# Local attention of a two-layer decoder: query projection and input transpose in other places of the step

### What is the reference?

```python
def _layer(x, wqkv, qs, ksc, wo, lg, lb, w1, b1, w2, b2):
    b, n, _ = x.shape
    h = shift_token(x)                      # second half of the features moved on by one token
    qkv = h @ wqkv
    q, k, v = jnp.split(qkv, 3, axis=-1)    # 512 columns each
    q, k, v = (to_heads(q), to_heads(k), to_heads(v))
    q = l2norm(q) * qs
    k = l2norm(k) * ksc
    q, k = rotary_xpos(q, k)
    o = local_attention(q, k, v)            # scores, band mask, softmax, mix
    o = o.transpose(0, 2, 1, 3).reshape(b, n, INNER)
    x = x + o @ wo
    ...                                     # gated MLP, another residual
```

### What does the change do?

Five orders are changed, and no instruction is added or left out. On POOL the copy of the next input (`XS`) goes ahead of the query addition. On PE the query projection of sequence k goes from the head of step k+1 to directly behind the scores of step k, and the transpose of the input goes from between the two sets of turned probabilities to ahead of the value projection. On ACT the query squares go ahead of the first exponential, and the shifted input is copied ahead of the values. On DVE the query rotation goes ahead of the residual addition, and the sums of the query squares ahead of the copy of the turned queries.

```diff
--- before.py
+++ after.py
@@ -1122,6 +1122,13 @@
                 kn = fields.QN[:, p, 1].rearrange("p (h d) -> p h d", h=LH)
                 pool.tensor_tensor(kn, kn, bcast(fields.RN[:, p, LH:2 * LH], 2, LD),
                                    ALU.mult).then_inc(s.k_norm.sem, 1)
+            if on[0]:
+                if self.previous is not None:
+
+                    pool.wait_ge(*s.added(1 - NG if isinstance(k, int) and k < G else 0))
+                pool.wait_ge(*s.x_turned(k - 1))
+                pool.tensor_copy(fields.XS[:, p, :], m.X[:, dyn(k, 1), :].rearrange("p a d -> p (a d)")
+                                 ).then_inc(s.xs_ready.sem, 1)
             if on[1]:
                 pool.wait_ge(*s.q_rot(a + 1))
                 pool.wait_ge(*s.q_turned(a - 1))
@@ -1131,13 +1138,6 @@
                 pool.wait_ge(*s.inverted(c + 1))
                 weights = fields.PR[:, 0].rearrange("p (c s) -> p c s", c=W)
                 pool.tensor_tensor(weights, weights, bcast(m.rs[:, 0:W], 2, S), ALU.mult).then_inc(s.scaled.sem, 1)
-            if on[0]:
-                if self.previous is not None:
-
-                    pool.wait_ge(*s.added(1 - NG if isinstance(k, int) and k < G else 0))
-                pool.wait_ge(*s.x_turned(k - 1))
-                pool.tensor_copy(fields.XS[:, p, :], m.X[:, dyn(k, 1), :].rearrange("p a d -> p (a d)")
-                                 ).then_inc(s.xs_ready.sem, 1)
             if on[1]:
                 pool.wait_ge(*s.k_rot(a + 1))
                 pool.wait_ge(*s.k_turned(a - 1))
@@ -1164,8 +1164,6 @@
             a, b, c, e, q = k - 1, k - 2, k - 3, k - 4, 1 - p
             if on[1]:
                 pe.wait_ge(*s.ht_ready(k))
-                pe.wait_ge(*s.q_rot(a))
-                project_to(0, 0, q, s.q_done)
                 pe.wait_ge(*s.k_rot(a))
                 project_to(1, 1, q, s.k_done)
             if on[4]:
@@ -1194,6 +1192,11 @@
                     last = pe.transpose(m.ps[7][:, i * S:(i + 1) * S], fields.QN[:, p, 1, i * S:(i + 1) * S],
                                         m.c("ident"))
                 last.then_inc(s.k_turned.sem, 1)
+            if on[0]:
+                pe.wait_ge(*s.xs_ready(k + 1))
+                pe.wait_ge(*s.q_rot(k))
+                pe.transpose(m.ps[0][:, 0:S], fields.XS[:, p, :], m.c("ident")).then_inc(s.x_turned.sem, 1)
+            if on[2]:
                 pe.wait_ge(*s.v_ready(b))
                 project_to(2, 2, p, s.v_done)
             if on[3]:
@@ -1201,10 +1204,6 @@
                 if on[2]:
                     pe.wait_ge(*s.k_ready(b + 1))
                 turn_probs(1)
-            if on[0]:
-                pe.wait_ge(*s.xs_ready(k + 1))
-                pe.wait_ge(*s.q_rot(k))
-                pe.transpose(m.ps[0][:, 0:S], fields.XS[:, p, :], m.c("ident")).then_inc(s.x_turned.sem, 1)
             if on[3]:
                 pe.wait_ge(*s.scaled(c + 1))
                 pe.wait_ge(*s.ot_ready(e + 1))
@@ -1223,6 +1222,10 @@
                                          fields.KT[rows, i, :], start=False, stop=i == W - 1,
                                          skip_group_check=True)
                 last.then_inc(s.scored.sem, 1)
+            if on[0]:
+                pe.wait_ge(*s.ht_ready(k + 1))
+                pe.wait_ge(*s.q_rot(k))
+                project_to(0, 0, p, s.q_done)
             if on[4]:
                 pe.wait_ge(*s.ot_ready(e + 1))
                 pe.wait_ge(*s.added(e))
@@ -1261,11 +1264,10 @@
 
         def step(k, p, on):
             a, b, c, e = k - 1, k - 2, k - 3, k - 4
-            if on[3]:
-                exp(c, 1 - p, 0)
             if on[1]:
                 squares(0, a, s.q_done, s.q_ss, s.q_sq)
             if on[3]:
+                exp(c, 1 - p, 0)
                 exp(c, 1 - p, 1)
             if on[2]:
                 act.wait_ge(*s.k_turned(b + 1))
@@ -1278,11 +1280,6 @@
                 act.wait_ge(*s.mixed(e + 1))
                 act.wait_ge(*s.projected(e))
                 act.activation(fields.OT[:, :], m.ps[6][:, :], ACT.Copy).then_inc(s.ot_ready.sem, 1)
-            if on[2]:
-                act.wait_ge(*s.v_done(b + 1))
-                act.wait_ge(*s.mixed(b - 1))
-                act.activation(fields.V[:, p, :, :], m.ps[2][:, :].rearrange("p (h d) -> p h d", h=LH),
-                               ACT.Copy).then_inc(s.v_ready.sem, 1)
             if on[0]:
                 act.wait_ge(*s.x_turned(k + 1))
                 act.wait_ge(*s.k_done(k - 1))
@@ -1290,6 +1287,11 @@
                 act.activation(fields.HT[0:64, p, :], m.ps[0][0:64, 0:S], ACT.Copy)
                 act.activation(fields.HT[64:128, p, 1:S], m.ps[0][64:128, 0:S - 1],
                                ACT.Copy).then_inc(s.ht_ready.sem, 1)
+            if on[2]:
+                act.wait_ge(*s.v_done(b + 1))
+                act.wait_ge(*s.mixed(b - 1))
+                act.activation(fields.V[:, p, :, :], m.ps[2][:, :].rearrange("p (h d) -> p h d", h=LH),
+                               ACT.Copy).then_inc(s.v_ready.sem, 1)
             if on[3]:
                 evacuate(c, 1)
                 evacuate(c, 0)
@@ -1333,20 +1335,20 @@
             if on[3]:
                 soft(c, 1 - p, 0)
                 soft(c, 1 - p, 1)
+            if on[1]:
+                rotate(0, a, s.q_sq, s.q_norm, s.q_rot)
             if on[5]:
                 dve.wait_ge(*s.projected(k - 4))
                 x = m.X[:, dyn(k - 5, 1), :].rearrange("p a d -> p (a d)")
                 dve.tensor_tensor(x, m.ps[3][:, 0:D], x, ALU.add).then_inc(s.added.sem, 1)
             if on[1]:
-                rotate(0, a, s.q_sq, s.q_norm, s.q_rot)
+                dve.wait_ge(*s.powered(a))
+                sums(0, s.q_ss)
             if on[2]:
                 dve.wait_ge(*s.q_turned(b + 1))
                 dve.wait_ge(*s.scored(b))
                 dve.tensor_copy(fields.QT[:, :, :].rearrange("p c s -> p (c s)"), m.ps[3][:, :]
                                 ).then_inc(s.q_ready.sem, 1)
-            if on[1]:
-                dve.wait_ge(*s.powered(a))
-                sums(0, s.q_ss)
             if on[3]:
                 dve.wait_ge(*s.exped(2 * c + 2))
                 dve.wait_ge(*s.scaled(c))
```

### What did one profiled run look like?

How to read it: one execution, slowest core, us unless ns; L and a number is a source line. 1 busy time by engine, 2 the same in 40 slices (tenths; PEclk the granted TensorE clock), 3 DMA queues, 4 the chain that set the end, 5 groups by cost and what they waited for, 6 DMA issues and landing times. The chain is left out here.

```text
span 3019.3 us, 70121 instructions
## 1 busy us (share of the span) xinstructions
PE 2439.9 (81%) x21664; PEld 1651.4 (55%) x21664; DVE 2083.6 (69%) x5041; ACT 1748.0 (58%) x3910; POOL 1918.1 (64%) x2241
## 2 busy tenths in 40 slices
PE   7879967878787888787799965589789989988983
PEld 4545644555554555553477753366456656656662
DVE  4765656777656777655677768778668776875876
ACT  4655565767625767621366664367457656756764
POOL 4745647777516777614798846667557666765864
PEclk9999988999998999999899977799899999999997
DMA  4221200000000000000000000023002202201201
GB/s 160 88 76 63 77 23 1 0 0 0 1 0 1 0 0 0 0 0 17 1 1 0 0 28 2 1 77 99 18 29 92 73 9 87 81 17 62 94 21 28
DMA packets 101693, 100.21 MB, mean 33 GB/s; under 512 B 10192, under 2 KB 98576, under 8 KB 100880
## 3 DMA queue, kind: packets, MB, share of 16 engines
q1 hardware_dynamic: 101520, 98.04, 9.9%
HBM read 17.06 MB, written 2.10 MB: 6 GB/s over the span
## 5 line engine op out<-in xcount | busy, mean ns | idle before, releaser
L715 DVE TENSOR_REDUCE small<-banks 128x8 f32<-128x1024 f32 x384 | 465.6, 1218 | 161.1 <-PE banks L594 154.7
L567 POOL CAST blocks<-stack 32x512 fp32r<-32x512 f32 x768 | 473.1, 616 | 73.3 <-PE banks L608 17.0
L670 ACT ACTIVATE ring<-banks 128x1024 f32<-128x1024 f32 x384 | 393.6, 1025 | 147.8 <-PE banks L608 141.2
L1053 POOL TENSOR_TENSOR small<-small,C 128x4 f32<-128x4 f32 (+1 forms) x128 | 157.7, 1232 | 362.6 <-DVE small L1016 358.4
L608 PE MATMUL banks<-blocks,stack 128*128 128x512 f32 x768 | 310.9, 483 | 22.8 <-ACT ring L670 11.9
L1252 ACT ACTIVATE arena<-banks,arena 128x128 f32<-128x128 f32 x512 | 228.4, 466 | 134.7 <-DVE arena L1328 134.7
L650 PE MATMUL banks<-ring 128*32 128x128 f32 x6144 | 214.7, 282 | 3.1 <-ACT ring L687 1.2
L650 PEld LDWEIGHTS banks<-ring 128*32 128x32 f32 x6144 | 161.6, 112 | 75.2 <-issue 43.5
L1154 PE MATMUL banks<-W,arena 128*128 128x512 f32 x384 | 193.2, 613 | 2.6 <-ACT arena L1291 2.6
L530 POOL TENSOR_TENSOR arena<-arena,ring 128x256 f32<-128x256 f32 x192 | 139.8, 735 | 86.1 <-PE banks L608 45.7
L1118 POOL TENSOR_TENSOR arena<-arena,C 128x16 f32<-128x16 f32 x64 | 186.1, 2907 | 12.4 <-DVE arena L1362 11.7
(11 more groups left out here) (282 smaller groups left out, 6757.3 us busy)
## 6 DMA issues: line engine op xcount, KB each, us to landing
stack<-ring SPq DMA_DIRECT2D x384, 128.0 KB, 2.1
stack<-arena SPq DMA_DIRECT2D x192, 128.0 KB, 2.1
W<-experts SPq DMA_DIRECT2D x4, 1220.0 KB, 5.3
W<-weights SPq DMA_DIRECT2D x1, 4422.0 KB, 16.0
ring<-ctx_t SPq DMA_DIRECT2D x16, 256.0 KB, 2.8
blocks<-small SPq DMA_DIRECT2D x192, 16.0 KB
X<-x SPq DMA_DIRECT2D x4, 512.0 KB, 6.4
out<-X SPq DMA_DIRECT2D x8, 256.0 KB, 2.3
```

Of the source, the lines that this page charges most:

```text
L567: pool.tensor_copy(m.QB[rows, t.par, :, j, :], m.Qd[rows, t.slot, :, t.half].bitcast(F32)).then_inc(s.blocked.sem, 1)
L670: act.activation(m.PTS[:, (2 * t.at + u) % 3], m.banks[:, 4:6, :], ACT.Exp, scale=scale).then_inc(s.exped.sem, 1)
L715: dve.tensor_reduce(m.mxs[:, t.par, 2 * u:2 * u + 2, :], m.banks[:, 2 * u:2 * u + 2, :].rearrange("p j (r s) -> p j r s", r=NU), AXX, ALU. ...
L1053: pool.tensor_tensor(m.rv[:, p, 0:n], m.ve[:, p, 0:n], m.c("minus_half")[:, 0:n], ALU.pow).then_inc(s.rstd.sem, 1)
```

### How long did it take before?

| what | value |
| --- | --- |
| time, median of 3 | 3024.64 us (3023.29 to 3025.44) |
| the profiled execution: time; span | 3021.15 us; 3019.3 us |
| PE, DVE, ACT, POOL busy over the span | 81%, 69%, 58%, 64% |
| stretch 480 to 740 us, inside the first local attention: PE, DVE, ACT, POOL busy | 213.78, 187.63, 181.09, 194.37 of 260.00 us |
| granted TensorE clock in that stretch | 0.96 of full speed |

### What was predicted before the run?

No engine was taken as full; a ring through four engines bounds each step. Savings of 0.9 and 0.3 us make 1.2 us, taken as 1.0 us over 64 steps, 64 us: 2960 us, between 2935 and 2995 us.

### Faster or slower?

Faster: a run takes 2.8% less time than it did.

The changed kernel takes 2941.1 us (median of 4; 2940.07 to 2941.77) where the kernel before took 3025.04 us in the same comparison: a ratio of 0.9723, 95% interval 0.9706 to 0.9739, some 84 us less. The profiled execution has a span of 2938.9 us.

What follows compares the result with a forecast made beforehand.

Steps and rivals of the forecast that it cites:

- The reciprocal, forecast 0.9 us sooner: On DVE: with the squares made while ACT waits for the maxima, the reciprocal was to come 0.9 us sooner each step.
- The first exponential was forecast to slip: On ACT: squares must await the projection behind the scores, so the first exponential may start 0.2 to 0.3 us later.
- The input's copy and transpose, forecast 0.3 us: Between POOL's division and the turned probabilities: moving the input's copy and transpose away was to give back 0.3 us a step.
- The room for shortening: PE's own work and POOL's list were to allow a step of about 9.5 us, but not much less.
- The residual addition: On DVE, now behind the rotation: it was said it may hold PE's query transposes by 0.1 us.
- The terms: The sooner reciprocal, 0.9 us, and the sooner turned probabilities, 0.3 us: together 1.2 us a step.
- the discount: The sum of 1.2 us a step was taken as only 1.0 us over 64 steps.
- The strongest other way: Squares hold ACT's first exponential by 0.62 us, DVE's order pays nothing: about 30 us over 64 steps, 3055 us; slower: 0.05.
- one ring: Each step's loop through four engines: scores, maxima, two exponentials, reciprocal, POOL's division, turned probabilities, next scores; 10.81 us shown.

### Why was the prediction right, and where its sum was short?

The prediction was 2960 us, between 2935 and 2995 us, faster; measured were 2941.1 us. The direction and the mechanism were right, and the gain, 84 us, was larger than the 64 us forecast.

**The main cause.** About 63 of the 84 us are shorter ordinary steps, 9.54 us in place of 10.69, and most of that comes from the queries' squares; the other 21 us are long steps at a lower clock that went. ACT (ScalarE) used to square the queries between the two sets of exponentials, and DVE waited for those squares, 1.4 us in a step, with the rotation, the copy of the queries, the sums and then the reciprocal behind it. With the queries projected directly behind the scores, the squares fall into time in which ACT was idle, and the reciprocal waits for the exponentials alone. With the moves of the queries alone the kernel took 0.9771 of the time before (69 us less, with what the clock gave beside it), and the step fell from 10.69 to 9.84 us: 0.85 of the 1.15 us.

**The reciprocal, forecast 0.9 us sooner.** It came 6.66 us behind the scores in place of 7.51, 0.85 us sooner. The first exponential was forecast to slip by 0.2 to 0.3 us and slipped from 2.58 to 2.83 us; the second set ended sooner none the less: the copy behind it on ACT starts 6.32 us behind the scores in place of 6.55.

**The input's copy and transpose, forecast 0.3 us.** The second set of probabilities starts 0.14 us behind POOL's division in place of 0.47 us, and with the moves of the input's copy, transpose and shift alone the step fell by 0.31 us.

**The room for shortening, forecast to end at steps of about 9.5 us.** The steps are 9.54 us, but that is what the two parts give, 10.69 less 1.15 us, and no run shows that PE's or POOL's own work sets a floor there. The residual addition, moved behind the rotation, was thought to hold the query transposes by 0.1 us. They start 1.02 or 1.07 us behind the start of the mixing in front of them on PE, 1.02 or 1.03 before, so it holds them by 0.05 us at most.

**What failed: the step from the sum to the time.** The terms summed to 1.2 us, and the loop gave 1.15 us. The prediction took 1.0 us off, for limits and interplay that did not show; the 0.15 us are 8 to 10 us over 64 steps. The first steps of a layer hardly shorten (three of the first layer: 28.5 us before, 28.3 us after), so the ordinary steps gave about 63 us, and the forecast of 64 us met them by luck: the discount and the filling steps cancelled.

**What was missed: the clock.** The loop of the kernel before was not uniform: 13 of its steps took 11.7 to 13.0 us, at a granted clock of 0.82 to 0.91, 21 us above the ordinary step in sum. At the first of them the granted clock is 0.50 from 489 to 495 us, and the scores there take 2.08 us in place of 1.16. The prediction read one undisturbed step and multiplied it, though the loop's mean clock of 0.96 said that not all steps were like it. With the value projection made twice, which fills 0.86 us of PE's idle time in a step and leaves the ordinary step as it is, all but two of the long steps vanished and the kernel before became 18 us faster (ratio 0.9935). So more work on PE brought this part back by itself; in the changed kernel, whose steps are shorter, the clock is 1.00 from 480 to 760 us as well. From 500 to 740 us PE is busy for 196.49 of 240.00 us in the kernel before, at a mean granted clock of 0.97, and for 214.62 us with the projection made twice, at 1.00.

**The strongest other way, 3055 us,** was that the squares hold the first exponential by their full 0.62 us, that the new order on DVE pays nothing back, and that the transpose still gives its 0.3 us. Its own terms make 0.32 us a step, some 20 us over 64 steps and 3045 us, not the 30 us that it put down. It did not come: the first exponential slipped by 0.25 us. Where it slipped more, the step still did not become longer than before: with the query projection behind the output projection the first exponential came 3.72 us behind the scores in place of 2.58, and the step was 10.44 us; about 52 us of the gain were lost. And with the projection where the change put it, but the squares between the exponentials, the step was 10.83 us, longer than before the change. Both kernels held the input's moves, which alone gave steps of 10.38 us, so of these two moves neither pays without the other; the pair does.

**What stays open.** Why the clock falls in one loop and not in another, no run shows; it is not settled by the length of a single wait. In the ordinary steps of the kernel before, TensorE waits 1.49 and 1.69 us in turn for the divided probabilities, and the same wait of 1.49 us stands once ahead of scores of 1.16 us (granted clock 1.00) and once ahead of scores of 2.08 us (0.50 from 567 to 570 us):

```profile
543.40 0.66 PE L1159 MATMUL banks<-C,arena 128*128 128x128 f32 x4 [1.49 <-DVE arena L1357]
...
545.59 1.16 PE L1222 MATMUL banks<-arena 64*128 64x128 f32 x16
...
564.76 0.65 PE L1159 MATMUL banks<-C,arena 128*128 128x128 f32 x4 [1.49 <-DVE arena L1357]
...
567.06 2.08 PE L1222 MATMUL banks<-arena 64*128 64x128 f32 x16
```

The kernel with the squares between the exponentials has TensorE waiting 1.48 and 1.67 us in turn for the residual addition, as long as that, is busy for 193.55 of 240.00 us (196.49 before), and keeps a clock of 1.00. Of the moves of the queries, those of the rotation and the sums on DVE were not tried apart from the others, nor the three moves of the input.

### What carries over to other kernels?

In a ring through several engines, look for an instruction that one engine makes late only because of its place in the list, while the same engine stands idle sooner; moving it costs little if its own input is there in that idle time (the first exponential slipped by 0.25 us here), so the producer may have to be moved as well. Two waits on one ring that ended in different places added up (0.31 and 0.85 us gave 1.15 us), and the sum needed no discount here, where the busiest engine, PE, was still idle for a tenth of the shorter steps (144.20 of 160.00 us busy). Before one step is multiplied by the count, list the lengths of all steps and their granted clock: here a mean of 0.96 hid 13 long steps, worth 21 of the 84 us gained.

### What did the runs show of the hardware?

Adding work made the kernel faster: a second value projection in each of the 64 steps, 0.86 us of TensorE each, took 18 us off 3019.75 us: from 500 to 740 us the granted clock was 1.00 with it and 0.97 without it. At each of the 13 long steps of the kernel before the granted clock was 0.50 of full speed for 2 to 6 us. The 16 score matmuls took 2.08 us at 0.50 (490.80 us) and 1.16 us at 1.00 (502.85 us), and the long steps were 1.0 to 2.3 us longer than the ordinary step of 10.69 us.
